# A new static order for turns five to nine of the attention in a one-core decoder layer

### Which function is being tuned?

```python
# 1. attention: HGRN with BitLinear (ternary weights, activations rounded to 8 bits per token)
f = sigmoid(bitlinear(x, Wf)); i = silu(bitlinear(x, Wi)) * (1 - f)
h = hgrn_scan(i, f)                       # h[t] = f[t] * h[t-1] + i[t], along the 512 tokens
o = rmsnorm(bitlinear(x, Wg)) * g_norm_weight * (h * sigmoid(h))
x = layernorm(x + bitlinear(o, Wo))
# 2. experts: a token's id chooses one of four 512 x 512 matrices
y = (silu(x @ C[e].T) * (x @ C[e].T)) @ C[e]
x = layernorm(x + y)
# 3. factors: the sum of eight 512 x 512 matrices
x = layernorm(x + (x @ factors.sum(0)) / sqrt(8) + bias)
```

### What was edited?

The order of the same calls changes on TensorE, ScalarE, VectorE and GpSimd, for `g = 4` to `7` and for the ninth turn. The first of these turns (`turn = MERGE + 1`) is taken out of the loop and written out; turns `MERGE + 2` to `N_GROUPS - 1` keep one loop, whose conditions on small `n` go. On TensorE two semaphore waits go, the one on `oqt` ahead of `transpose_x` in the loop and the one on `o` ahead of the first `down`, and `transpose_a` and `transpose_m` change places with products. No instruction's size or operand changes.

```diff
@@ -448,49 +448,58 @@
                 token_of_row(0)
                 add_factor(6)
 
-                for turn in range(MERGE + 1, N_GROUPS):
+                g, p, n = MERGE + 1, MERGE, 1
+                scale_o(p)
+                quantise_o(p)
+                token_of_row(n)
+                add_factor(7)
+                power_2(n - 1)
+                scale_g(g)
+                power_x(g + 2)
+                number_rows(p)
+                power_1(p)
+                power_2(n)
+                scatter_rows(p)
+                add_bias(n - 1)
+                token_of_row(n + 1)
+
+                for turn in range(MERGE + 2, N_GROUPS):
                     g, p, n = turn, turn - 1, 2 * turn - LEAD
                     scale_o(p)
                     quantise_o(p)
+                    number_rows(p)
+                    token_of_row(n)
                     power_2(n - 1)
-                    if turn == MERGE + 1:
-                        add_factor(7)
-                    token_of_row(n)
+                    token_of_row(n + 1)
                     scale_g(g)
-                    if n >= 2:
-                        add_bias(n - 2)
-                    if n >= 3:
-                        power_3(n - 3)
-                        store(n - 3)
-                    number_rows(p)
-                    if n >= 2:
-                        power_3(n - 2)
-                    token_of_row(n + 1)
+                    if is_group(g + 2):
+                        power_x(g + 2)
+                    add_bias(n - 2)
+                    power_3(n - 3)
+                    add_bias(n - 1)
+                    store(n - 3)
+                    power_3(n - 2)
                     power_1(p)
-                    if n >= 2:
-                        store(n - 2)
-                    add_bias(n - 1)
                     power_2(n)
                     scatter_rows(p)
-                    if is_group(g + 2):
-                        power_x(g + 2)
+                    store(n - 2)
 
                 p, n = N_GROUPS - 1, TAIL - 2
                 scale_o(p)
                 quantise_o(p)
+                number_rows(p)
+                power_2(n - 1)
                 power_3(n - 3)
                 token_of_row(n)
-                power_2(n - 1)
+                token_of_row(n + 1)
+                power_1(p)
                 add_bias(n - 2)
-                store(n - 3)
-                number_rows(p)
-                power_1(p)
                 scatter_rows(p)
                 power_3(n - 2)
-                token_of_row(n + 1)
+                store(n - 3)
+                power_2(n)
                 add_bias(n - 1)
                 store(n - 2)
-                power_2(n)
 
                 token_of_row(TAIL)
                 for n in range(TAIL, N_SLOTS + 3):
@@ -712,75 +721,103 @@
                 high_a(0)
                 norm_1(MERGE - 1)
 
-                for turn in range(MERGE + 1, N_GROUPS):
+                g, p, n = MERGE + 1, MERGE, 1
+                square_x(g + 2, 0)
+                silu_z(n - 1)
+                silu_i(g, 0)
+                square_o(p, 0)
+                high_h(n - 1)
+                square_g(g, 0)
+                square_o(p, 1)
+                tanh_f(g, 0)
+                square_g(g, 1)
+                tanh_f(g, 1)
+                forget(g, 0)
+                high_a(n)
+                silu_i(g, 1)
+                square_2(n - 1)
+                x_by_channel(g + 1)
+                silu_z(n)
+                o_by_channel(p)
+                silu_h(g, 0)
+                high_h(n)
+                max_row(g + 1)
+                forget(g, 1)
+                norm_2(n - 1)
+                square_x(g + 2, 1)
+                high_a(n + 1)
+                square_1(p)
+                silu_h(g, 1)
+                high_m(n - 1)
+                square_2(n)
+                norm_1(p)
+                norm_2(n)
+
+                for turn in range(MERGE + 2, N_GROUPS):
                     g, p, n = turn, turn - 1, 2 * turn - LEAD
                     silu_z(n - 1)
                     if turn == MERGE + 2:
                         high_of_factors()
+                    if is_group(g + 2):
+                        square_x(g + 2, 0)
                     square_o(p, 0)
+                    high_h(n - 1)
+                    silu_i(g, 0)
+                    tanh_f(g, 0)
+                    square_g(g, 0)
                     square_o(p, 1)
-                    high_h(n - 1)
-                    tanh_f(g, 0)
-                    tanh_f(g, 1)
-                    silu_i(g, 0)
-                    silu_i(g, 1)
-                    forget(g, 0)
-                    forget(g, 1)
-                    high_a(n)
-                    square_2(n - 1)
-                    square_g(g, 0)
-                    square_g(g, 1)
                     if is_group(g + 1):
                         x_by_channel(g + 1)
+                    high_a(n)
+                    if is_group(g + 1):
                         max_row(g + 1)
-                    norm_2(n - 1)
-                    silu_h(g, 0)
-                    if n >= 2:
-                        high_m(n - 2)
-                    silu_h(g, 1)
-                    if n >= 3:
-                        square_3(n - 3)
-                    silu_z(n)
-                    o_by_channel(p)
-                    if is_group(g + 2):
-                        square_x(g + 2, 0)
-                    if n >= 3:
-                        norm_3(n - 3)
-                    high_h(n)
-                    if n >= 2:
-                        square_3(n - 2)
+                    square_2(n - 1)
+                    tanh_f(g, 1)
+                    square_g(g, 1)
+                    forget(g, 0)
+                    silu_i(g, 1)
+                    high_m(n - 2)
                     if is_group(g + 2):
                         square_x(g + 2, 1)
+                    forget(g, 1)
+                    silu_z(n)
+                    norm_2(n - 1)
+                    square_3(n - 3)
+                    o_by_channel(p)
+                    silu_h(g, 0)
+                    high_h(n)
+                    norm_3(n - 3)
+                    high_m(n - 1)
+                    square_3(n - 2)
                     high_a(n + 1)
                     square_1(p)
-                    if n >= 2:
-                        norm_3(n - 2)
-                    high_m(n - 1)
+                    silu_h(g, 1)
+                    norm_3(n - 2)
                     square_2(n)
                     norm_1(p)
                     norm_2(n)
 
                 p, n = N_GROUPS - 1, TAIL - 2
+                square_o(p, 0)
                 silu_z(n - 1)
-                square_o(p, 0)
                 square_o(p, 1)
                 high_h(n - 1)
+                o_by_channel(p)
+                square_2(n - 1)
+                high_a(n)
                 square_3(n - 3)
-                high_a(n)
-                norm_3(n - 3)
-                square_2(n - 1)
-                o_by_channel(p)
                 high_m(n - 2)
+                square_1(p)
                 norm_2(n - 1)
                 silu_z(n)
-                square_1(p)
+                norm_1(p)
                 high_h(n)
+                norm_3(n - 3)
+                high_a(n + 1)
+                high_m(n - 1)
                 square_3(n - 2)
-                norm_1(p)
-                high_a(n + 1)
+                square_2(n)
                 norm_3(n - 2)
-                high_m(n - 1)
-                square_2(n)
                 norm_2(n)
 
                 silu_z(TAIL - 1)
@@ -1084,65 +1121,94 @@
 
                 low_a(0)
 
-                for turn in range(MERGE + 1, N_GROUPS):
+                g, p, n = MERGE + 1, MERGE, 1
+                scale_x(g + 1)
+                output(p, 0)
+                hidden(n - 1)
+                output(p, 1)
+                rescale_f(g, 0)
+                rescale_i(g, 0)
+                rescale_f(g, 1)
+                rescale_i(g, 1)
+                low_h(n - 1)
+                max_o(p, 0)
+                max_o(p, 1)
+                quantise_x(g + 1)
+                residual_2(n - 1)
+                gate_i(g, 0)
+                low_a(n)
+                scans(g, 0)
+                max_x(g + 2, 0)
+                weigh_g(g, 0)
+                hidden(n)
+                weigh_g(g, 1)
+                gate_i(g, 1)
+                low_h(n)
+                residual_1(p)
+                scans(g, 1)
+                low_a(n + 1)
+                residual_2(n)
+                low_m(n - 1)
+                max_x(g + 2, 1)
+
+                for turn in range(MERGE + 2, N_GROUPS):
                     g, p, n = turn, turn - 1, 2 * turn - LEAD
+                    if is_group(g + 1):
+                        scale_x(g + 1)
                     output(p, 0)
-                    hidden(n - 1)
                     output(p, 1)
                     rescale_f(g, 0)
```

(104 more changed lines are left out.)

### Where does the old version spend its time?

The page is one execution under the profiler, slowest core; times in us unless marked ns, Lnnn a source line. Parts: engine busy times, 40 slices in busy tenths (PEclk is TensorE's granted clock), DMA queues, the critical chain, the costliest instruction groups (busy, mean ns, idle before and its releaser), DMA issues.

```text
span 363.7 us, 5740 instructions
## 1 busy us (share of the span) xinstructions
PE 284.2 (78%) x1518; PEld 212.9 (59%) x1518; DVE 224.8 (62%) x488; ACT 230.7 (63%) x456; POOL 200.4 (55%) x381
## 2 busy tenths in 40 slices
PE   1277457575696797998998999498699999999950
PEld 1255225242474585776877677376488888888640
DVE  4699999999386669849856764433344444444420
ACT  3789877968366696877867766434455555555440
POOL 2465867758556257566746847534344444444542
PEclk9998759695599999999999999989999999999995
DMA  7999968762983621013002201201411111100000
GB/s 235 391 388 386 249 116 165 148 142 71 190 164 73 114 71 47 11 47 118 0 31 87 61 29 60 87 29 58 117 44 49 54 58 35 55 31 24 29 8 0
DMA packets 17406, 37.02 MB, mean 102 GB/s; under 512 B 1503, under 2 KB 1631, under 8 KB 17376
## 3 DMA queue, kind: packets, MB, share of 16 engines
q0 software_dynamic: 6496, 15.74, 18.6%
q1 hardware_dynamic: 10880, 20.92, 17.2%
HBM read 26.68 MB, written 10.76 MB: 103 GB/s over the span
## 4 chain that ended last, share of the span: by engine, by line
PE 36%; issue 8%; POOL 6%; ACT 6%; DVE 5%; DMA 5%; POOLq 0%; DVEq 0%; ACTq 0%; SPq 0%
PE bank_m L1316 4%; PE bank_m L1320 4%; PE bank_m L1317 4%; PE bank_z L1316 3%; PE bank_z L1317 3%; PE bank_z L1320 3%; DMA sorted_rows<-r,place 3%; PE bank_y L1316 3%; PE bank_y L1317 3%; PE bank_y L1320 3%; PE bank_tr L1285 2%; DMA rows<-sorted_rows 2%; PE bank_q L1285 2%; POOL n_d L313 2%; POOL x L353 1%
## 5 line engine op out<-in xcount | busy, mean ns | idle before, releaser
L312 POOL TENSOR_SCALAR n_v<-n_dev 128x1 f32<-128x1 f32 (+1 forms) x46 | 9.8, 214 | 66.1 <-ACT x L642 28.1
L1316 PE MATMUL bank_y<-c_hi,h_hi 128*128 x76 | 31.6, 416 | 3.5 <-issue 1.8
L1316 PE MATMUL bank_z<-c_hi,a_hi 128*128 x76 | 32.6, 429 | 2.2 <-ACT a_hi L610 2.0
L1316 PE MATMUL bank_m<-f_hi,m_hi 128*128 128x512 f32 x76 | 31.8, 419 | 1.7 <-ACT m_hi L610 1.7
L930 DVE TENSOR_TENSOR act_z<-bank_z,act_z 128x512 f32<-128x512 f32 x19 | 13.1, 691 | 32.2 <-ACT act_z L624 31.9
L1317 PE MATMUL bank_z<-c_lo,a_hi 128*128 x76 | 31.5, 414 | 0.0
L358 POOL DMA_INDIRECT out<-r,token_of x19 | 20.7, 1088 | 19.5 <-ACT r L649 16.4
L1317 PE MATMUL bank_y<-c_lo,h_hi 128*128 x76 | 30.1, 396 | 0.0
L1317 PE MATMUL bank_m<-f_lo,m_hi 128*128 128x512 f32 x76 | 30.1, 396 | 0.0
L313 POOL TENSOR_TENSOR n_d<-n_v,minus_half 128x1 f32<-128x1 f32 (+1 forms) x46 | 27.7, 603 | 3.8
L353 POOL TENSOR_TENSOR x<-x,bias_b 128x512 f32<-128x512 f32 x19 | 24.6, 1296 | 6.8 <-PE bank_q L1285 6.4
(11 more groups left out here) (205 smaller groups left out, 856.4 us busy)
## 6 DMA issues: line engine op xcount, KB each, us to landing
f_sum<-in_factors POOLq DMA_DIRECT2D x7, 1024.0 KB, 9.4
rows<-sorted_rows SPq DMA_DIRECT2D x19, 256.5 KB, 2.8
xs<-in_x SPq DMA_DIRECT2D x8, 512.0 KB, 6.5
c_stage<-in_ctx_t SPq DMA_DIRECT2D x4, 1024.0 KB, 14.3
sorted_rows<-pad_row SPq DMA_DIRECT2D x1, 1539.0 KB, 20.5
w_stage<-in_wf_t SPq DMA_DIRECT2D x1, 1024.0 KB, 8.9
w_stage<-in_wi_t SPq DMA_DIRECT2D x1, 1024.0 KB, 11.1
w_stage<-in_wg_t SPq DMA_DIRECT2D x1, 1024.0 KB, 13.2
```

The costliest lines, as they stand in the source:

```text
L1316: t.matmul(bank[:], hi[:, c, :], w_hi(c), start=(c == 0), stop=False)
```

### How long did it take before?

| what | value |
|---|---|
| time, median of 3 runs | 368.54 us (367.43 to 371.08) |
| the profiled execution: its own time | 365.52 us |
| its span | 363.7 us |
| mean granted clock of TensorE | 0.928 |
| TensorE matmul busy | 284.2 us (78% of the span) |
| VectorE busy | 224.8 us (62%) |
| ScalarE busy | 230.7 us (63%) |
| GpSimd busy | 200.4 us (55%) |

### What was predicted before the run?

TensorE was taken to bound the stretch where fed, chains through other engines elsewhere. Gains of 2 (fifth turn), 4 (loop) and 5.5 us (ninth), less 1.5 for new waits, took 10 us off 368.5: 358.5 us, range 353 to 364.5.

### Did it help?

The kernel after the change took 349.52 us (median of 4 runs, 349.13 to 351.62), the kernel before 369.8 us beside it (4 runs, 367.43 to 371.08). Ratios and intervals here leave out executions more than 1.5% slower than the fastest of their kernel, while the medians include them.

What follows compares the result with a forecast made beforehand.

Steps and rivals of the forecast that it cites:

- What bounds the stretch: Between 100.6 and 262.5 us: TensorE sets the end where it is fed, chains through the other engines where it is not.
- The cap of 8 us on the three looped turns: Looped turns, 129.1 to 222.7 us: they can lose 8 us at most, with TensorE needing some 28.5 us a turn.
- The loop, 4 us forecast: Three looped turns: down covers the copy to xq_t and the earlier scatter brings rows sooner, 4 us off.
- The ninth turn, 5.5 us forecast: Ninth turn with handover: earlier project_back and oq_t copy bring the scatter forward by about 7 us; 5.5 us taken.
- the step by which waits for act_z and h_lo would remain: Ninth turn: these waits stay, so 5.5 us is taken though the scatter comes forward by about 7 us.
- The pair that the prediction took for the core: Ninth turn: project_back ahead of a product, oq_t copy ahead of ScalarE's squares; scatter about 7 us earlier.
- The fifth turn, 2 us forecast: Fifth turn: project_g and down stand ahead of the transpose that waited 2.65 us for sorted rows; 2 us off.
- The wait that the prediction expected behind the new place of the transposes: Fifth turn: the up product follows its transposes with nothing between; no separate size, within the 2 us taken.
- The discount of 1.5 us for new waits: Whole change: waits that the new order creates take 1.5 us off the 11.5 us sum of gains.
- The rival that square_o behind square_g on ScalarE would hold transpose_o back: Five turns: 1 us lost in each, nothing else gained, 373.5 us; slower by over 1% had chance 0.04.

### Why was the prediction wrong: right in direction, half the size?

The main cause, outright: TensorE, which bounds these turns, waits less. Its new order puts independent work between steps that depend on each other, and the new orders of ScalarE, VectorE and GpSimd bring forward what it waits for, above all by moving copies ahead of squares and norms. In the changed turns TensorE's waits fell from about 21.8 to 7.3 us, and those turns became 18.0 us shorter, with the same work in them. Of the 18.0, 14.5 us are these waits, about 1.4 us a clock that no longer falls (an estimate, below), and 2 us lie in no single wait that the profile lists. The kernel went from 369.8 to 349.5 us. That each stretch owes its gain to its own orders is shown by runs; which wait went by which move is read from the traces.

**What bounds the stretch: right.** The prediction held TensorE to be the bound where it is fed. It is: the eighth turn now has it busy for 27.89 of 28.00 us, with no wait listed. The cap of 8 us on the three looped turns was nearly reached, with 6.8 us.

**The loop, 4 us forecast, 6.8 measured: mis-sized.** The step named two gains, the copy to xq_t covered by a product and the rows scattered earlier. Both came: the wait of 1.83 us for xq_t and those of 0.50 and 0.77 us for rows are gone. What it left out is that the kernel before had 6.0 us of TensorE waits in these turns, of which 1.83 us were for act_z and 1.06 us short ones; only 0.7 us remain in all. With GpSimd's loop in its old order, all but one small operation that VectorE needs early, the kernel took 352.15 us and the loop 2.0 us more, so that order with its early rows is worth about 2 us. The other 4.8 us lie in the orders of TensorE, ScalarE and VectorE and in the place of that one operation, and these were not separated. TensorE's loop order put back against the new orders of the other three gave 366.7 us and a loop 16.7 us longer, as ScalarE stood 4.13 us for one copy and held the next one back; that shows the four orders depend on each other, and is no share of the 6.8.

**The ninth turn, 5.5 us forecast, 8.7 measured: mis-sized.** With only this turn in its old order the kernel took 358.0 us, and with only this turn in the new order 360.1 us; both ways it changed between 39.9 and 31.1 or 31.2 us. It was the largest term, as forecast, and the last scatter came forward by about 10 us instead of 7. What failed is the step by which waits for act_z and h_lo would remain: those of 1.50 us for h_lo, 0.93 us for m_hi and 1.52 us for act_z behind the old turn's last products all vanished, and one of 0.67 us for an earlier act_z is new. The wait for h_lo went because a product now stands between two transposes that shared a bank and had stood back to back. Those for m_hi and act_z went on another path, which the prediction did not have: the copies had stood on ScalarE behind norms, and the norms waited 3.16 and 1.93 us for n_b, a 128x1 result that GpSimd computed behind the late scatter. No run separates these three. The pair that the prediction took for the core is the early copy to oq_t and the early project_back. The copy moved up alone in the old turn brought it from 39.9 to 37.8 us (355.5 us for the kernel), and project_back moved late in the new turn took it from 31.2 to 34.5 us (351.75 us for the kernel). These two are no clean shares, since the clock fell in both.

**The clock: left out.** In the old ninth turn TensorE stood 3.52 us, and the granted clock then fell to its lower level, 1.2 GHz, for some 3 us: one product took 3.85 us from start to start instead of about 2.9, and the transposes ahead of it twice their time. In the new order it stayed at 1.00 (2.4 GHz) all through. I estimate 1.4 us from these lengths. The run with only the ninth turn old shows the same fall (0.61 behind the wait of 3.52 us), and the one with only the ninth turn new shows none. The stretch of the kernel before, with the clock behind the five engines' busy times:

```profile
232.00:236.00 4.00, 1.10 (x12) 0.92 (x12) 1.45 (x4) 2.36 (x5) 1.28 (x6) 1.00 0.07 27
236.00:240.00 4.00, 3.21 (x10) 2.72 (x11) 0.69 (x1) 2.03 (x3) 2.79 (x5) 0.57 0.00 0
```

The Trainium skill, page "TensorE: Matmul & The Clock Gate", section "What's actually happening", says that the clock is gated by how busy TensorE has recently been, and its table names these two states. These rows agree, as the fall comes behind 1.10 us busy of 4.00; that the length of a wait alone does not tell is shown in the last section.

**The fifth turn, 2 us forecast, 2.5 measured: right** within what that turn varies. In its old order it took 28.5 us in one run and 27.1 us in another that began it 4 us later and waited 1.67 instead of 2.65 us for rows; in the new order it took 26.0 to 26.2 us in seven profiles. So the order's own share is 1 to 2.5 us. The wait that the prediction expected behind the new place of the transposes came, with 0.78 us for a_hi.

**The discount of 1.5 us for new waits: right that they come, too small, and not decisive.** TensorE has new waits of 0.35, 0.78, 0.54, 0.40, 0.20 and 0.67 us, 2.9 us in all; the measured gains of the turns above are already net of them. The waits that went were larger than was taken. The rival that square_o behind square_g on ScalarE would hold transpose_o back did not come about: transpose_o shows no wait at all in the turns that have a square_g, and the 0.40 and 0.20 us in the ninth turn are for GpSimd's o_tok.

**What profiles did not hold.** The stretches explain 18.0 us, the two profiled executions differ by 15.6, and the timed medians by 20.3. The profiled execution of before took 365.5 us, while the timed ones had a median of 369.8. A kernel with turns five to eight in the old order began the fifth turn at 104.7 instead of 100.6 us and ran the sixth in 33.8 us at a clock of 0.95 instead of 32.3 at 1.00. The code ahead of the fifth turn is the same in all nine profiles, and it took 100.6 to 104.7 us; that of the kernel before happens to be the shortest, and its 365.5 us are below all 13 executions timed later (366.0 to 371.7 us). How much of the 20.3 us is this stays open, as the timed executions left no trace. By the profiles alone the change is worth 15.6 us, which from 368.5 us gives 352.9, just outside the range of 353 to 364.5; so the forecast was off by its terms and not by the noise alone.

### What carries over to other kernels?

In a kernel of fixed in-order programs, add up every bracketed wait of the bound engine in the stretch before pricing a reorder; pricing only the longest ones took half the gain here. Where two dependent transposes stood back to back, a product of 2.9 us between them took away the whole wait of 1.50 us. Where the bound engine waits for a copy although its source has long been ready, look at what stands ahead of the copy on its own engine: here it was a norm that waited for a 128x1 result from a third engine. And move producer and consumer together: one engine's loop order put back alone cost 9 us here (GpSimd, for the most part through a single small operation that VectorE stood behind) and 17 us (TensorE).

### What did the runs show of the hardware that was not expected?

The length of a wait did not tell whether the granted clock would fall behind it. In the old ninth turn with the copy moved up, the longest gap was 1.11 us, with 0.60 and 0.62 us beside it; TensorE was busy for about 2.3 us of the 4 from 223 to 227 us (0.89 of 2.00 from 223 to 225, then 1.38 of 2.00), and the clock was 0.56 and 0.58 in the next four. In the new kernel it was busy for 3.50 us of the 5 from 222 to 227 us, with gaps of 0.40, 0.20 and 0.90 us, and the clock stayed at 1.00:

```profile
222.00:227.00 5.00, 3.50 (x26) 2.09 (x25) 2.62 (x9) 2.91 (x6) 2.64 (x8) 1.00 0.20 76
...
227.00:245.40 18.40, 16.82 (x83) 13.22 (x81) 7.61 (x18) 11.79 (x22) 10.93 (x21) 1.00 0.29 101
```

So several short gaps close together can cost the clock here. But a longer one need not: in the fifth turn of the kernel before, TensorE was busy for 0.75 us of 3.40 around its wait of 2.65 us, and the clock stayed at 1.00.

```profile
108.60:112.00 3.40, 0.75 (x5) 0.37 (x4) 1.34 (x5) 0.00 (x0) 2.61 (x5) 1.00 0.87 226
```

And with TensorE's loop in its old order it waited three times for a_hi, 1.96, 1.97 and 1.97 us. The clock fell behind the first alone; these are the stretches behind the three:

```profile
158.80:162.80 4.00, 4.00 (x11) 3.15 (x12) 3.08 (x10) 3.89 (x10) 3.04 (x9) 0.57 0.16 66
...
194.30:198.30 4.00, 4.00 (x23) 3.38 (x24) 2.43 (x6) 3.90 (x10) 3.05 (x9) 1.00 0.16 66
...
228.00:232.00 4.00, 3.98 (x21) 3.38 (x22) 2.51 (x6) 3.91 (x9) 3.05 (x9) 1.00 0.18 72
```

What decides between these cases stays open. For a reorder it means that a loss or a gain by the clock, such as the 1.4 us above, can come or go with small changes of the order, and that shortening the longest wait does not surely bring it back.
